# Four hand-laid instruction orders of an eight-core audio tower, laid anew

## The chip, the cores and the metric

One Trainium2 chip, eight of its cores. Each core runs the same program on its own eighth of the batch, with no traffic between cores. The metric is the device time in microseconds (us) of the slowest core, the median of several executions. On every core five engines work side by side: TensorE (PE, matrix products; PEld is its weight load), ScalarE (ACT, activations and copies), VectorE (DVE), GpSimd (POOL) and SyncE (SP, which issues the transfers). Each runs its own instructions strictly in the order in which they were written, and semaphores hold one back until another has done its part.

## What is computed

The input is 64 sequences of 375 steps with 64 channels. Cut to what matters, the reference is:

```python
h = tokenizer(x)                       # 4 dense layers with tanh, a filter of 15 taps, stride 2 -> 188 steps
h = h + attention0(layernorm(h))       # 32 heads of 2 channels, rms-normed q and k, causal softmax
h = h + experts(layernorm(h))          # gate, the best 2 of 16 experts, relu, a norm at the end
h = h + attention1(layernorm(h))       # 8 heads of 8 channels, normed q and k
h = h + half_ffn(layernorm(h))         # gelu layers for the better half of the steps, by a router

# attention1: each row keeps its 56 largest scores, the rest is masked
attn = einsum('bhnd,bhmd->bhnm', q, k) * hd ** -0.5
_, top_idx = top_k(attn, int(N * 0.3))          # N = 188, k = 56
attn = softmax(attn + mask(top_idx))
out = einsum('bhnm,bhmd->bhnd', attn, v)
```

## The kernel before

A core has eight sequences, in four pairs (numbers 0 to 3). The program is one function, `audio_tower`, that writes all instructions of all engines. Each stage is a small step function for each engine, and a step has a name such as `x:3.5` (expert 5 of unit 3) or `score:1.0` (scores of attention1, pair 1, chunk 0). The units n of the middle stages (`y0T` to `x:n`, `qk1`) are first the two sequences of pair 0 by themselves (n = 0, 1) and then pairs 1 to 3 whole (n = 2, 3, 4). Attention0 (`a`, `rows`) and the later stages go by pair (i = 0 to 3). So `x:3` holds the experts of pair 2 and leads to `heads:2` and `score:2`; attention0 of pair 3 (`rows:3`, `a:3`) and the back part of pair 0 (`y1T:0` to `ffT:0`) run beside it.

The steps, in the order in which one pair meets them:

- `tok`, `parts`, `rows`, `ra`, `rb`: tokenizer, and q and k of attention0 split into bfloat16 terms and turned (the copies `qT` and `kT` of L516 on ACT, L708 to L733 on PE). `parts:3` and `rows:3` are those of pair 3, whose attention0 is `a:3`.
- `a:i.n`: attention0, scores L756 and L765 and values L784 on PE, exponentials L1294 and L1295 on ACT.
- `y0T`, `yn0T`, `proj0`, `hn1T`, `gate`, `gT`: the chain from attention0 to the experts. PE turns, DVE norms, ACT copies: `hn1T` on ACT is L1311, `gate` on PE L844, `gexp` on ACT L1316, `gT` on PE L852 and on ACT L1321. `rc` is the root of that norm on ACT (L1485 and L1474 to L1478), taken up by DVE at L1741.
- `x:n.e`: expert e, two products on PE (L873, L874), relu and copy on ACT (L1330, L1332), a product on POOL (L1585), the way down on PE (L887, L890).
- `moeT`, `hn2T`, `qk1`, `parts1`, `heads`: norm and q, k of attention1. `heads` is L981 on PE and L1390 on ACT.
- `score:i.k`: chunk k of eight; PE L1026 and L1029, ACT copies L1397 and L1400 into `w_s`. `max:i.k` on DVE is the first maximum (`first_max`, L1986) and `exps:i.k` on ACT the exponential (L1406, L1410).
- the top-k of each chunk on DVE (`topk`, L1988 to L2004): 56 values are found eight at a time by MAX8 and MATCH_REPLACE8. It is cut into 39 *picks* for a chunk, 312 for a pair, 1248 in all. A pick has no place of its own in the order. `fill()` stands between the other DVE instructions, and the table `FILLS` says how many picks it puts there; the picks go strictly by pair and chunk.
- `un:i.k` on ACT (L1417) takes the exponential of what was not kept, once DVE has picked the chunk; `kept` on POOL subtracts; `val` is the product with v (PE L1053 to L1067, ACT copies L1425).
- `y1T`, `yn1T`, `proj1`, `h3T`, `route`, `ffz0`, `ffz1`, `ffo`, `ffT`: the back part. On ACT `y1T` is L1438, `yn1T` L1443, `h3T` L1448, `route` L1453, `gelu0` and `gelu1` L1458, `ffo` L1464. `v1` (L1081 on PE) makes the v of attention1.

The orders are four strings of step names, `PE_ORDER`, `ACT_ORDER`, `POOL_ORDER` and `DVE_ORDER` (L213 to L300), with the list `FILLS` behind them. The program walks through each string and calls the step functions. Nothing else decides the order.

Of the kernel before, what the change touches and what calls it, by code (L numbers as in the profile page):

```python
# [228 lines left out]
score:1.3 val:0.15 score:1.4 score:1.5 hn1T:3 score:1.6 rows:3.0 rows:3.1 rows:3.2 score:1.7 rows:3.3 rows:3.4
rows:3.5 val:0.16 rows:3.6 rows:3.7 y1T:0 gate:3 v0:3 yn1T:0 proj1:0 gT:3 v1:1 x:3.0 x:3.1 x:3.2 x:3.3 x:3.4 x:3.5  # L230
h3T:0 x:3.6 x:3.7 route:0 x:3.8 x:3.9 ffz0:0 x:3.10 x:3.11 ffz1:0 x:3.12 x:3.13 ffo:0 x:3.14 x:3.15 ffT:0 a:3.0
x:3.17 a:3.1 val:1.0 a:3.2 a:3.3 moeT:3 val:1.1 a:3.4 a:3.5 a:3.6 val:1.2 a:3.7 a:3.8 a:3.9 val:1.3 a:3.10 hn2T:3
a:3.11 val:1.4 a:3.12 qk1:3 a:3.13 a:3.14 a:3.15 val:1.5 a:3.16 a:3.17 val:1.6 y0T:4 val:1.7 yn0T:4 val:1.8 proj0:4
val:1.9 val:1.10 heads:2 val:1.11 hn1T:4 score:2.0 val:1.12 gate:4 score:2.1 score:2.2 score:2.3 score:2.4 score:2.5
score:2.6 gT:4 score:2.7 val:1.13 val:1.14 x:4.0 x:4.1 x:4.2 v1:2 x:4.3 x:4.4 x:4.5 val:1.15 x:4.6 x:4.7 x:4.8 x:4.9
val:1.16 x:4.10 y1T:1 x:4.11 x:4.12 x:4.13 yn1T:1 x:4.14 x:4.15 proj1:1 x:4.17 moeT:4 h3T:1 route:1 ffz0:1 ffz1:1
ffo:1 ffT:1 hn2T:4 val:2.0 qk1:4 val:2.1 val:2.2 val:2.3 val:2.4 val:2.5 val:2.6 val:2.7 heads:3 val:2.8 score:3.0
score:3.1 val:2.9 score:3.2 val:2.10 score:3.3 score:3.4 score:3.5 score:3.6 score:3.7 v1:3 val:2.11 val:2.12
val:2.13 val:2.14 spread:0 val:2.15 spread:1 val:2.16 y1T:2 yn1T:2 proj1:2 h3T:2 route:2 ffz0:2 spread:2 ffz1:2
# [1922 lines left out]
```

## Time and profile before

| | |
|---|---|
| median of 3 runs | 686.12 us (685.75 to 686.65) |
| the profiled execution | 686.91 us |
| its span, slowest core (core 7) | 685.4 us |
| PE busy | 468.7 us, 68% |
| DVE busy | 517.8 us, 76% |
| ACT busy | 432.7 us, 63% |
| POOL busy | 162.3 us, 24% |
| moved by DMA | 5.11 MB |

The span runs from the first to the last instruction; the time of the execution is 1.5 us longer. Busy shares are means over stages that differ much: DVE does little in the first 160 us and nearly all of the top-k after them, so where each engine is full has to be read by stretches of the span.

### The profile page before, as it was taken

The page shows a single profiled execution, that of the slowest core. Times are in us where ns is not written, and L with a number is a line of the kernel's source. Part 1 is how long each engine was busy: PE and PEld are TensorE (multiplying, and loading weights), DVE is VectorE, ACT ScalarE, POOL GpSimd, SP SyncE. Part 2 cuts the span into 40 slices and gives each one's busy share as a digit, 9 for nine tenths or more (in the row PEclk, how much of TensorE's full clock was granted, in tenths as well). Part 3 has the DMA queues.
Part 4 walks back from the last instruction along what each step waited for, and adds up shares of the span by engine and source line. Part 5 has one row for each costly group of instructions (what it writes and reads, how often), then busy time and mean ns, then how long its engine had stood idle before and what let it go on. Part 6 is the DMA issues. An engine that isn't in the chain of part 4 may idle for free.

```text
span 685.4 us, 14720 instructions; the slowest of 8 cores (678.1 to 685.4 us)
## 1 busy us (share of the span) xinstructions
PE 468.7 (68%) x3717; PEld 275.1 (40%) x3717; DVE 517.8 (76%) x2505; ACT 432.7 (63%) x1194; POOL 162.3 (24%) x194
## 2 busy tenths in 40 slices
PE   4478967899846899973798986497675446413145
PEld 2345544554425446542543554243353233312122
DVE  5361222346989999648999998999999999999812
ACT  2356768889886689899577878776568333211122
POOL 7000005340122471330165131073040000111100
PEclk9999869996555799985589996597556555555555
DMA  6000000000000000000000000000000000000000
GB/s 201 21 2 1 2 1 2 0 3 2 2 0 2 2 1 2 3 1 1 2 1 2 3 2 2 0 2 0 1 1 2 0 12 5 3 1 1 1 0 6
DMA packets 1758, 5.11 MB, mean 7 GB/s; under 512 B 162, under 2 KB 1038, under 8 KB 1548
## 3 DMA queue, kind: packets, MB, share of 16 engines
q1 hardware_dynamic: 1676, 4.18, 2.0%
q8 instruction: 31, 0.51, 0.3%
q14 instruction: 51, 0.42, 0.2%
...
## 4 chain that ended last, share of the span: by engine, by line
PE 31%; ACT 25%; issue 20%; DVE 19%; POOL 2%; DMA 1%; ACTq 1%; DVEq 0%; POOLq 0%; SPq 0%
DVE w_s L2003 7%; DVE m L1998 5%; PE ps_s L756 3%; ACT e_s L1410 3%; ACT squared L1485 3%; PE ps_s L873 3%; ACT w_s L1400 2%; PE ps_s L765 2%; PE ps_y L784 2%; PE ps_y L890 2%; ACT w_s L1397 2%; PE ps_vx L1067 1%; ACT w_s L1417 1%; POOL hp L1585 1%; ACT e L1294 1%
## 5 line engine op out<-in xcount | busy, mean ns | idle before, releaser
L2003 DVE MATCH_REPLACE8 w_s<-m,w_s 128x188 f32<-128x188 f32 x672 | 220.4, 336 | 0.0
L1998 DVE MAX8 m<-w_s 128x8 f32<-128x188 f32 x576 | 169.4, 340 | 0.0
L1590 POOL TENSOR_TENSOR e_s<-e_s,w_s 128x564 f32<-128x564 f32 x32 | 44.2, 1380 | 211.9 <-ACT w_s L1417 211.8
L1585 POOL TENSOR_TENSOR hp<-hrg 128x376 f32<-128x376 f32 (+1 forms) x80 | 65.1, 829 | 75.6 <-ACT hrg L1332 65.9
L873 PE MATMUL ps_s<-hn1T,pack_up 128*128 128x376 f32 (+1 forms) x160 | 62.0, 477 | 5.7 <-ACT hrg L1332 4.1
L1053 PE MATMUL ps_u<-pack_tok,e_s 128*128 128x128 f32 x64 | 24.1, 377 | 60.7 <-POOL e_s L1590 49.4
L1294 ACT ACTIVATE e<-ps_s 128x752 f32<-128x752 f32 x64 | 51.1, 798 | 18.6 <-PE ps_y L788 14.7
L1417 ACT ACTIVATE w_s<-w_s,nmax 128x188 f32<-128x188 f32 x96 | 36.6, 447 | 38.6 <-DVE w_s L2003 38.6
L1425 ACT COPY pt<-ps_u 128x380 f32<-128x380 f32 x64 | 30.1, 471 | 42.3 <-PE ps_u L1055 42.0
L1067 PE MATMUL ps_vx<-pt,vp 128*32 128x188 f32 (+2 forms) x384 | 38.6, 355 | 20.9 <-ACT pt L1425 20.7
L1330 ACT ACTIVATE hrg<-ps_s,pack_down 128x376 f32<-128x376 f32 (+1 forms) x80 | 41.6, 520 | 17.1 <-PE ps_s L874 15.6
L2003 DVE MATCH_VALUE_LOAD w_s<-m,w_s 128x8 f32 x672 | 51.8, 77 | 0.8 <-ACT e_s L1410 0.6
L756 PE MATMUL ps_s<-hidden_keys,ident_b 128*128 128x496 bf16 x128 | 44.3, 433 | 6.7 <-ACT e L1295 6.5
L1067 PEld LDWEIGHTS ps_vx<-pt,vp 128*32 128x32 f32 x384 | 31.1, 141 | 31.1 <-issue 28.7
L1410 ACT ACTIVATE e_s<-w_s,nmax 128x188 f32<-128x188 f32 x96 | 36.3, 441 | 4.6 <-ACT nmax L1406 0.4
L1053 PEld LDWEIGHTS ps_u<-pack_tok,e_s 128*128 128x128 f32 x64 | 9.2, 144 | 72.2 <-issue 70.2
L873 PEld LDWEIGHTS ps_s<-hn1T,pack_up 128*128 128x128 f32 x160 | 27.6, 207 | 23.7 <-issue 21.9
L1986 DVE MAX8 m<-w_s 128x8 f32<-128x188 f32 x96 | 27.4, 343 | 12.8 <-ACT w_s L1400 12.6
L784 PE MATMUL ps_y<-e,vp 128*32 128x188 f32 x448 | 34.1, 382 | 1.0 <-ACT y L1359 0.7
L765 PEld LDWEIGHTS ps_s<-qT,kT 15*128 15x128 bf16 x512 | 20.1, 100 | 32.9 <-issue 32.7
L1332 ACT COPY hrg<-ps_s 128x376 f32<-128x376 f32 (+1 forms) x80 | 32.8, 409 | 0.0
L890 PE MATMUL ps_y<-hp,pack_down 128*64 128x376 f32 (+1 forms) x160 | 29.1, 439 | 4.4 <-POOL hp L1585 4.2
...
## 6 DMA issues: line engine op xcount, KB each, us to landing
...
hsum<-in_rows SPq DMA_DIRECT2D x1, 2.5 KB
```

Source lines behind the costliest of these rows:

```text
L756: pe.matmul(ps_s[n % 2][:, b, 0:2 * UNIT], ident_b[:], hidden_keys[:].unsqueeze(1).broadcast_to([P, 2, UNIT]), start=True, stop=False, ski ...
L784: pe.matmul(o[32 * c:32 * c + 32, T * u:T * u + T], vp0[0][:, u, w], e0[:, n % 2, c, 0:T], start=(m == 0), stop=False, skip_group_check=True)
L873: pe.matmul(bank(e % 2)[:, c], w1e[:, e, :], hn1T_room[:, c], start=True, stop=True)
L890: pe.matmul(ps_y[r:r + D, c], w2e[:, e, :], hp[:, e % RING, c], start=(e == 1), stop=(e >= E - 2), skip_group_check=True).then_inc(*pe_f.s ...
L1067: last = pe.matmul(ps_v[32 * g:32 * g + 32, T * u + n0:T * u + n1], vp1[m][:, u, 32 * h:32 * h + 32], pt[m][:, at:at + n1 - n0], start=(j ...
L1294: act.activation(dst[:, :, :, 0:T], src[:, :, :, 0:T], ACT.Exp)
L1410: last = act.activation(e_s[:, k, t, :], w_s[:, k, t, :], ACT.Exp, bias=nmax[:, k, t:t + 1])
L1417: last = act.activation(w_s[:, k, t, :], w_s[:, k, t, :], ACT.Exp, bias=nmax[:, k, t:t + 1])
L1585: pool.tensor_tensor(hp[:, e % RING, c], hr[:, e % RING, c], hg[:, e % RING, c], ALU.mult).then_inc(*pool_f.step(f"hp{e}"))
L1590: pool.tensor_tensor(e_s[:, k], e_s[:, k], w_s[:, k], ALU.subtract).then_inc(*pool_t.step(f"kept{k}"))
L1998: dve.max(m8[:, k, t, :], w_s[:, k, t, :]).then_inc(*dve_t.step(f"k{k}r{r}m{t}"))
L2003: dve.match_replace(w_s[:, k, t, :], m8[:, k, t, :], w_s[:, k, t, :], NEG)\
```

## The change

Only the four strings and `FILLS` differ. On every engine the new string holds the same steps as the old one, each once; `FILLS` has the same number of entries and the same sum, 1248. Buffers, semaphores and instructions are untouched. Two lines of the string for ACT stand for the rest:

```diff
-exps:1.0 exps:1.1 score:1.2 rc:3 score:1.3 score:1.4 parts:3.2 exps:1.2 exps:1.3 rows:3.0 exps:1.4 rows:3.1
-score:1.5 score:1.6 rows:3.2 exps:1.5 rows:3.3 exps:1.6 rows:3.4 score:1.7 val:0.15 rows:3.5 un:1.0 exps:1.7
...
+exps:1.0 rc:3 score:1.2 parts:3.2 score:1.3 exps:1.1 score:1.4 score:1.5 exps:1.2 exps:1.3 exps:1.4 score:1.6
+exps:1.5 exps:1.6 score:1.7 val:0.15 rows:3.0 un:1.0 y1T:0 exps:1.7 rows:3.1 hn1T:3 rows:3.2 yn1T:0 rows:3.3 gexp:3
```

Three places are shown as the engine meets them. A row is the line, the operation, what it writes and reads, and the shape.

**ACT, from the last exponentials of pair 1 to the gate of `x:3`** (`hn1T` feeds the gate; `qT` and `kT` on L516 are the steps `rows:3`). Before:

```order
L1410 ACTIVATE e_s<-w_s,nmax 128x188 x3
L516 COPY qT<-ps_y 128x752
L1438 COPY y<-ps_vx 128x376
L1311 COPY hn1T<-ps_vx 64x376
L516 COPY kT<-ps_y 128x752
L1173 COPY vp<-ps_y 128x8x4x2
L1173 COPY vp<-ps_y 60x8x4x2
L1173 COPY vp<-ps_y 128x8x4x2
L1173 COPY vp<-ps_y 60x8x4x2
L1443 COPY x_room<-ps_u 128x188
L1316 ACTIVATE gs<-gs 94x4
L1321 COPY gT<-ps_vx 48x376
```

and now:

```order
L1438 COPY y<-ps_vx 128x376
L1406 ACTIVATE nmax<-m 128x3
L1410 ACTIVATE e_s<-w_s,nmax 128x188 x3
L516 COPY kT<-ps_y 128x752
L1311 COPY hn1T<-ps_vx 64x376
L516 COPY qT<-ps_y 128x752
L1443 COPY x_room<-ps_u 128x188
L516 COPY kT<-ps_y 128x752
L1316 ACTIVATE gs<-gs 94x4
L516 COPY qT<-ps_y 128x752
L516 COPY kT<-ps_y 128x752
L1321 COPY gT<-ps_vx 48x376
```

Of the eight `rows:3` copies, seven stood ahead of `hn1T` and one behind it. Now two stand ahead, four between `hn1T` and `gT`, and two behind `gT`, ahead of and among the first experts; the `vp` copies (`v0:3`) went there too.

**ACT, the gelus of pair 0 among the experts of `x:3`** (L1458 is gelu, L1417 an exponential, L1330 and L1332 are one expert). Before:

```order
L1458 ACTIVATE hidden<-ps_vx,pack_down 128x376
L1330 ACTIVATE hrg<-ps_s,pack_down 128x376
L1332 COPY hrg<-ps_s 128x376
L1330 ACTIVATE hrg<-ps_s,pack_down 128x376
L1332 COPY hrg<-ps_s 128x376
L1458 ACTIVATE hidden<-ps_u,pack_down 128x376
L1417 ACTIVATE w_s<-w_s,nmax 128x188 x3
```

and now:

```order
L1458 ACTIVATE hidden<-ps_vx,pack_down 128x376
L1330 ACTIVATE hrg<-ps_s,pack_down 128x376
L1332 COPY hrg<-ps_s 128x376
L1330 ACTIVATE hrg<-ps_s,pack_down 128x376
L1332 COPY hrg<-ps_s 128x376
L1330 ACTIVATE hrg<-ps_s,pack_down 128x376
L1332 COPY hrg<-ps_s 128x376
L1417 ACTIVATE w_s<-w_s,nmax 128x188 x3
L1330 ACTIVATE hrg<-ps_s,pack_down 128x376
L1332 COPY hrg<-ps_s 128x376
L1330 ACTIVATE hrg<-ps_s,pack_down 128x376
L1332 COPY hrg<-ps_s 128x376
```

The row that follows is the second gelu. The first gelu stood behind expert 9 and stands behind expert 2 now, and the exponential `un:1.2`, which stood ahead of both, is between them.

**ACT, ahead of the scores of pair 2** (L1390 is `heads:2`, L1397 and L1400 are `score:2`, L1485 to L1478 the root `rc:4`, L1425 copies of `val:1`, L1311 is `hn1T:4`). Before:

```order
L1485 ACTIVATE squared,lnt<-cen 94x64 x4
L1474 ACTIVATE lnt<-lnt,eps 94x4
L1476 ACTIVATE lnt<-lnt 94x4
L1478 ACTIVATE lnt<-lnt 94x4
L1425 COPY pt<-ps_u 128x380
L1390 COPY qT<-ps_s 128x752 x2
L1390 COPY kT<-ps_s 128x752 x2
L1425 COPY pt<-ps_u 60x380
L1311 COPY hn1T<-ps_vx 64x376
L1397 COPY w_s<-ps_s 128x376
L1400 COPY w_s<-ps_s 64x188 x2
```

and now:

```order
L1425 COPY pt<-ps_u 60x380
L1390 COPY qT<-ps_s 128x752 x2
L1390 COPY kT<-ps_s 128x752 x2
L1485 ACTIVATE squared,lnt<-cen 94x64 x4
L1474 ACTIVATE lnt<-lnt,eps 94x4
L1476 ACTIVATE lnt<-lnt 94x4
L1478 ACTIVATE lnt<-lnt 94x4
L1425 COPY pt<-ps_u 128x380
L1397 COPY w_s<-ps_s 128x376
L1400 COPY w_s<-ps_s 64x188 x2
L1425 COPY pt<-ps_u 60x380
L1397 COPY w_s<-ps_s 128x376
```

The root and one copy went from ahead of `heads:2` to behind it, and `hn1T` from ahead of the first chunk to behind the fourth.

On the other engines the same stretches are laid anew to match. PE takes `h3T:0`, `route:0` and `ffz0:0` of the back part between experts 2 and 3 of `x:3` (before: between 5 and 10), and `heads:2` ahead of `val:1.10` (before: behind it). DVE takes the norm `h1:3` behind the first maximum of pair 1 (before: behind the second). In the first 300 us the moves are short: `a:0.1` goes ahead of `rows:0.6` on PE, `ra:1` ahead of `a:0.3` on ACT, `rows:2.0` and `rows:2.1` ahead of `score:0.7` on PE, and steps of the tokenizer shift by one or two places. Behind `ffT:2` of pair 2 the orders of PE, ACT and POOL are the same but for `un:3.1`, one place later. Up to the first maximum of pair 1 DVE has, before and now, made exactly the 312 picks of pair 0, and up to the first maximum of pair 2 exactly the 624 of pairs 0 and 1; up to that of pair 3 it has made 870 of 936 before and 882 now.

## Rows read from the trace of the kernel before

**Rows 1.** The spans and clocks of cores, two of the eight.
```profile
core 1: 678.1 us, clock 0.729
...
core 7: 685.4 us, clock 0.726
```

**Rows 2.** Busy by stretch, core 7: PE, PEld, DVE, ACT, POOL; clock, DMA, GB/s.
```profile
302.00:340.00 38.00, 20.35 (x140) 13.72 (x140) 34.27 (x179) 28.75 (x88) 4.05 (x7) 0.54 0.00 1
340.00:420.00 80.00, 71.43 (x707) 40.59 (x706) 78.34 (x394) 63.57 (x172) 29.87 (x30) 0.91 0.01 2
420.00:520.00 100.00, 68.66 (x374) 36.85 (x370) 95.02 (x481) 72.00 (x207) 30.50 (x30) 0.69 0.00 1
520.00:650.00 130.00, 53.97 (x257) 32.43 (x255) 126.04 (x652) 40.04 (x110) 12.75 (x10) 0.50 0.01 3
```

**Rows 3.** Timeline of DVE: start, us, instruction, count, [idle before <-releaser].
```profile
285.49 0.33 DVE L2003 MATCH_REPLACE8 w_s<-m,w_s 128x188 f32<-128x188 f32 x1
297.24 0.95 DVE L1845 RECIPROCAL rec<-ps_vx 94x128 f32<-94x128 f32 x1 [11.41 <-PE ps_vx L1008]
...
301.82 0.87 DVE L1986 MAX8 m<-w_s 128x8 f32<-128x188 f32 x3 [3.11 <-ACT w_s L1400]
302.85 0.87 DVE L1986 MAX8 m<-w_s 128x8 f32<-128x188 f32 x3 [0.15 <-ACT w_s L1400]
...
309.08 0.16 DVE L1741 SCALAR_TENSOR_TENSOR lnt<-lnt 94x4 f32<-94x4 f32 x1 [0.95 <-ACT lnt L1478]
...
319.24 0.87 DVE L1986 MAX8 m<-w_s 128x8 f32<-128x188 f32 x3 [1.54 <-ACT w_s L1400]
```

**Rows 4.** DVE's waits from 301 to 649.2 us: in total, times, longest.
```profile
DVE m L1986 <- ACT w_s L1400: 8.9, 13, 3.1
DVE lnt L1741 <- ACT lnt L1478: 3.3, 8, 1.0
```

**Rows 5.** Timeline of DVE, its last pick.
```profile
648.92 0.34 DVE L2003 MATCH_REPLACE8 w_s<-m,w_s 128x188 f32<-128x188 f32 x1
```

**Rows 6.** Timeline of DVE on core 1, its first maximum of pair 1.
```profile
293.59 0.87 DVE L1986 MAX8 m<-w_s 128x8 f32<-128x188 f32 x3 [3.13 <-ACT w_s L1400]
```

**Rows 7.** Timeline of ACT from hn1T to gT of `x:3`.
```profile
329.49 0.76 ACT L516 COPY qT<-ps_y 128x752 bf16<-128x752 bf16 x1
...
330.52 0.47 ACT L1311 COPY hn1T<-ps_vx 64x376 f32<-64x376 f32 x1
...
334.85 0.55 ACT L1173 COPY vp<-ps_y 128x64 f32<-128x64 f32 x4 [2.79 <-PE ps_y L690]
...
340.48 0.47 ACT L1321 COPY gT<-ps_vx 48x376 bf16<-48x376 bf16 x1 [4.57 <-PE ps_vx L852]
```

**Rows 8.** Timeline of ACT, table loads of the gelu and of the exponential behind it.
```profile
360.68 1.28 ACT L1458 ACT_TABLE_LOAD   x1 [0.59 <-PE ps_vx L1130]
...
365.60 1.28 ACT L1417 ACT_TABLE_LOAD   x1 [0.91 <-DVE w_s L2003]
```

**Rows 9.** PE's waits from 340 to 420 us, the longest.
```profile
PE ps_s L873 <- ACT hrg L1332: 1.8, 1, 1.8
```

**Rows 10.** Timeline of ACT up to the copies of `heads:2`.
```profile
413.24 0.26 ACT L1485 ACTIVATE squared<-cen 94x64 f32<-94x64 f32 x1
...
415.27 0.48 ACT L1425 COPY pt<-ps_u 128x380 f32<-128x380 f32 x1
415.89 1.47 ACT L1390 COPY qT<-ps_s 128x752 bf16<-128x752 bf16 x2 [0.15 <-PE ps_s L981]
```

**Rows 11.** Timeline of DVE, the last pick of pair 1 and the first maximum of pair 2.
```profile
419.84 0.34 DVE L2003 MATCH_REPLACE8 w_s<-m,w_s 128x188 f32<-128x188 f32 x1
420.55 0.87 DVE L1986 MAX8 m<-w_s 128x8 f32<-128x188 f32 x3 [0.36 <-ACT w_s L1400]
```

**Rows 12.** Timeline of ACT, the same copy of h on core 1, then on core 7.
```profile
56.08 0.37 ACT L1205 COPY h<-ps_vx 94x256 f32<-94x256 f32 x1
...
59.66 0.37 ACT L1205 COPY h<-ps_vx 94x256 f32<-94x256 f32 x1 [0.87 <-PE ps_vx L664]
```

More of the change, by code:

```diff
@@ L229 @@
[L229 to L238, printed above, removed]
@@ L239 @@
[L239 removed]
+x:1.16 x:0.16 x:4.16 x:3.16 x:2.16 tok:0.0 tok:0.1 tok:0.2 wc:0.0 tok:0.3 wc:0.1 tok:0.4 tok:0.5 tok:0.12 v0:0
+tok:0.13 tok:1.0 tok:1.1 tok:1.2 tok:1.3 rows:0.0 rows:0.1 rows:0.2 rows:0.3 tok:1.4 rows:0.4 rows:0.5 a:0.0 a:0.1
+rows:0.6 rows:0.7 a:0.2 tok:1.5 a:0.3 a:0.4 a:0.5 a:0.6 tok:1.12 a:0.7 a:0.8 tok:1.13 a:0.9 a:0.10 y0T:0 tok:2.0
+a:0.11 tok:2.1 yn0T:0 a:0.12 a:0.13 tok:2.2 proj0:0 a:0.14 tok:2.3 hn1T:0 tok:2.4 gate:0 a:0.15 a:0.16 tok:2.5
@@ new lines @@
+a:2.16 val:0.12 a:2.17 heads:1 y0T:3 val:0.13 yn0T:3 score:1.0 val:0.14 score:1.1 proj0:3 score:1.2 score:1.3
+val:0.15 score:1.4 hn1T:3 rows:3.0 score:1.5 score:1.6 score:1.7 val:0.16 rows:3.1 y1T:0 rows:3.2 gate:3 yn1T:0
+rows:3.3 proj1:0 rows:3.4 rows:3.5 gT:3 rows:3.6 v1:1 x:3.0 x:3.1 rows:3.7 x:3.2 h3T:0 v0:3 route:0 ffz0:0 x:3.3
+x:3.4 x:3.5 ffz1:0 x:3.6 x:3.7 x:3.8 x:3.9 ffo:0 x:3.10 ffT:0 x:3.11 x:3.12 x:3.13 val:1.0 x:3.14 x:3.15 val:1.1
+a:3.0 x:3.17 val:1.2 moeT:3 a:3.1 a:3.2 a:3.3 val:1.3 a:3.4 a:3.5 val:1.4 a:3.6 a:3.7 val:1.5 a:3.8 a:3.9 a:3.10
@@ new lines @@
+hn2T:3 a:3.11 qk1:3 a:3.12 a:3.13 a:3.14 val:1.6 a:3.15 a:3.16 val:1.7 a:3.17 y0T:4 val:1.8 yn0T:4 val:1.9 proj0:4
+heads:2 val:1.10 score:2.0 score:2.1 val:1.11 score:2.2 val:1.12 score:2.3 hn1T:4 score:2.4 score:2.5 gate:4
+score:2.6 val:1.13 score:2.7 gT:4 v1:2 val:1.14 x:4.0 x:4.1 val:1.15 x:4.2 x:4.3 val:1.16 x:4.4 x:4.5 y1T:1 x:4.6
+x:4.7 yn1T:1 x:4.8 x:4.9 proj1:1 x:4.10 x:4.11 x:4.12 x:4.13 x:4.14 x:4.15 h3T:1 x:4.17 route:1 ffz0:1 moeT:4 ffz1:1
+ffo:1 ffT:1 val:2.0 val:2.1 val:2.2 hn2T:4 val:2.3 qk1:4 val:2.4 val:2.5 val:2.6 val:2.7 val:2.8 val:2.9 heads:3
@@ L240 @@
+val:2.10 score:3.0 score:3.1 val:2.11 score:3.2 score:3.3 score:3.4 score:3.5 score:3.6 val:2.12 score:3.7 v1:3
+val:2.13 val:2.14 spread:0 val:2.15 spread:1 val:2.16 y1T:2 yn1T:2 proj1:2 h3T:2 route:2 ffz0:2 ffz1:2 spread:2
 ffo:2 ffT:2 val:3.0 val:3.1 val:3.2 val:3.3 val:3.4 val:3.5 val:3.6 val:3.7 val:3.8 val:3.9 val:3.10 val:3.11
@@ L273 @@
-parts1:3.0 val:2.4 val:2.5 parts1:3.1 val:2.6 parts1:3.2 val:2.7 heads:3 un:2.5 val:2.8 score:3.0 val:2.9 score:3.1
-score:3.2 exps:3.0 score:3.3 score:3.4 exps:3.1 score:3.5 exps:3.2 exps:3.3 val:2.10 exps:3.4 val:2.11 exps:3.5
-un:2.6 score:3.6 val:2.12 val:2.13 exps:3.6 un:2.7 score:3.7 val:2.14 val:2.15 exps:3.7 v1:3 y1T:2 yn1T:2 rr:2
-un:3.0 h3T:2 route:2 gelu0:2 gelu1:2 ffo:2 ffT:2 val:3.0 un:3.1 val:3.1 val:3.2 val:3.3 un:3.2 val:3.4 val:3.5
+x:0.2 x:0.3 yn0T:1 x:0.4 parts:1.2 x:0.5 tok:2.5 x:0.6 rc:1 x:0.7 x:0.8 rows:1.0 x:0.9 hn1T:1 ra:2 x:0.10 x:0.11
@@ L277 @@
+score:3.6 val:2.12 exps:3.5 exps:3.6 val:2.13 un:2.7 score:3.7 val:2.14 exps:3.7 val:2.15 v1:3 y1T:2 yn1T:2 rr:2
+un:3.0 h3T:2 route:2 gelu0:2 gelu1:2 ffo:2 ffT:2 val:3.0 val:3.1 un:3.1 val:3.2 val:3.3 un:3.2 val:3.4 val:3.5
 un:3.3 val:3.6 val:3.7 un:3.4 val:3.8 val:3.9 un:3.5 val:3.10 val:3.11 un:3.6 val:3.12 val:3.13 un:3.7 val:3.14
```

94 lines of the change are left out of this document (45 added, 49 removed), and 14 rows, old and new, of the table FILLS.

## The prediction

> **What bounds the kernel now.** I first read the cores. They differ by 7 us, from 678.1 to 685.4, and the slowest sets the time [rows 1]. Then busy time by stretch [rows 2]. From 420 to 650 us DVE is busy 221.1 of 230 us, PE 122.6 and ACT 112.0. From 340 to 420 us two engines are nearly full, DVE with 78.3 and PE with 71.4 of 80. Only from 302 to 340 us does DVE lose 3.7 us of 38. So behind 302 us the kernel is bound by DVE's top-k.
>
> DVE's timeline says what DVE waits for. The last pick of pair 0 begins at 285.49, and then DVE has nothing to pick until pair 1's scores come: it idles 11.41 and 3.11 us, and the first maximum of pair 1 begins at 301.82 [rows 3]. From there to the last pick at 648.92 [rows 5] are 347.1 us. In them DVE idles 12.2 us in two kinds of wait, 8.9 for scores (the 3.11 included) and 3.3 for a root on ACT [rows 4]. Behind the last pick come 36 us of a tail (685.4 less 649.3) whose order does not change.
>
> Core 1 has the same shape. Its first maximum of pair 1 begins at 293.59 [rows 6] and its span is 678.1, which leaves 384.5 us; on core 7 it is 685.4 less 301.82 = 383.6 us. So the time is **the moment of that first maximum plus 384 us**, and the spread of the cores arises ahead of it. It does so early: the same copy begins at 56.08 us on core 1 and at 59.66 on core 7 [rows 12], 3.6 of the 8.2 us.
>
> There is a second point of that kind. The order lets DVE run out of picks of pair 1 just when pair 2's scores come: the last pick begins at 419.84, the first maximum of pair 2 at 420.55 behind 0.36 us of idle [rows 11]. DVE meets both chains there, its own work and the supply of scores by PE and ACT. The later of the two sets the time. At pair 3's first maximum 66 picks are still left before the change and 54 after it, so a late score costs nothing there.
>
> **The change, part by part.** Nothing is added or removed in the source: same steps, same picks, same buffers, no transfer moved. All cost is in what waits for what. Behind the last pick nothing changes, 0 us.
>
> *Ahead of the first maximum of pair 1.* Each step here shifts by a place or two. The one I can price is `ra:1`, which goes ahead of one exponential of attention0, so that the chain behind it can begin one instruction of ACT earlier; a large one such as the L516 copy takes 0.76 us [rows 7]. DVE is not the bound there, as its 11.41 and 3.11 us of idle show. I take **-0.8 us**. The ends are the 3.6 us by which two cores with one order already differ at one point [rows 12], to either side.
>
> *DVE behind it, pair 1.* Three waits stand here: 0.95 us for the root, 0.15 and 1.54 for scores [rows 3], 2.6 us. The root now stands directly behind one exponential step instead of behind two and a chunk of scores, and DVE makes its input one maximum earlier: the 0.95 goes. The 1.54 us came while ACT made `qT` and `kT` copies between the scores of chunks 3 to 6; these are now behind the last chunk, so I let that wait shrink to a third. Sum: about **-2.0 us**, ends 0 and -2.6. With the first term DVE reaches the end of its picks of pair 1 **2.8 us** earlier.
>
> *Supply of pair 2, start of the experts.* `hn1T` was copied at 330.52 [rows 7], long after its input, behind seven copies of L516. One of them takes 0.66 us, from 329.49 to the next start at 330.15. Now two stand ahead: five fewer, 3.3 us. Some of it is lost, since PE must still deliver the scores that ACT now takes sooner. I take **-2.5 us**, ends 0 and -3.3. The copies fill the idle 2.79 and 4.57 us of ACT behind `hn1T` [rows 7], where they cost nothing. Two copies and the `vp` copies (0.55) now stand behind `gT`, 1.9 us. ACT is idle for 16.4 us of the 80 that follow [rows 2], which hides a part; I take less than half, **+0.8 us**, ends 0 and +1.9.
>
> *Table loads among the experts.* ACT needs one table for gelu and another for the exponential. Before, the pair of gelus costs a load of 1.28 us, and the exponential behind it another of 1.28 us [rows 8]. Now an exponential stands between the two gelus: gelu, exponential, gelu, exponential, four loads instead of two. PE waited once for ACT in this stretch, 1.8 us, just behind the load at 365.60 [rows 9], and not behind the other. So of two more loads I charge one such wait: **+1.8 us**, ends 0 (ACT is idle 16.4 of the 80 us, rows 2) and 4.1, both loads with the 0.59 and 0.91 us of idle ahead of them [rows 8]. The Trainium skill ("ScalarE: Activation LUTs", section "What ACT_TABLE_LOAD costs") speaks against this move: it adds a drain of about 1.38 us to each load, about 2.66 us a switch, so that two more are some 5.3 us. The trace confirms the 1.28 us; a drain has no row of its own, and the idle of 0.59 and 0.91 us is all that could hold it. By the page the sum below would come out 3.5 us higher, near 687.5.
>
> *Supply of pair 2, its end.* The root `rc:4` (from 413.24 to 415.27) and a copy of 0.48 us go behind `heads:2` on ACT, and PE's `val:1.10` too; ACT had waited only 0.15 us for PE there [rows 10]. At most 2.5 us, at least 0; I take about half, **-1.4 us**.
>
> Supply: -0.8 -2.5 +0.8 +1.8 -1.4 = **-2.1 us**. DVE: **-2.8 us**. The later one counts, -2.1. For the rest of pair 2 and pair 3 I leave DVE's waits as they are: some places get better, `exps:2.0` goes behind the second chunk, `un:1.7` and `un:2.3` later. The profiled execution, 686.91, would become 684.8; the median of the runs is 0.8 below it, 686.12, and so the forecast is **684.0 us**.
>
> **The rivals.**
>
> *The experts of pair 2 come late: slower.* For it: PE is at 71.4 of 80 us in 340 to 420 [rows 2], DVE has no pick left at 420, and every us of delay there is a us of time. Both new loads with their idle cost 4.1, the moved copies 1.9. `h3T`, `route` and `ffz0` follow each other on PE with one or no expert between, each behind a copy on ACT; three such hand-overs at the 0.6 us of rows 8 make 1.8. Together 7.8, against -0.8, -2.5 and -1.4: +3.1, so **689.2 us**. It decides as soon as PE waits for `hrg` in `x:3` by more than about 5 us instead of 1.8. Against it: ACT has 16.4 us of idle there. The rule on table loads of the Trainium skill (the page and section named above) belongs to this rival and would push the same way; the rows alone carry its price here.
>
> *Supply stays, gain in DVE hidden: no change.* DVE arrives earlier at pair 2 and waits there longer for scores that come at the old moment, because the start gained is lost on the way to `heads:2`. Only -0.8 or less is left: **685.6 us**.
>
> *The start moves.* The cores lie 8 us apart at pair 1's first maximum with the same order [rows 3, 6]. Small shifts in the first 100 us could put core 7 and its like where core 1 is, or push them by as much as the 3.6 us of rows 12. That gives 684.0 less 3.6 = **680.4**, or **687.6**. For it: the spread itself. Against: the slowest of eight cores counts, and it gets faster only if all late cores do.
>
> That the change does not do what it says is excluded by the orders themselves.
>
> **Chances.** Forecast 0.40, late experts 0.24, hidden 0.16, start earlier 0.10, start later 0.10. What a measurement of this kernel can tell from no change is 0.2%, 1.4 us. Faster than 684.75: most of the forecast's own case (0.34), the early start (0.10), a little of the hidden one (0.02), 0.46. Within 684.75 to 687.49: the rest of the forecast's (0.06), 0.14 of the hidden one and 0.02 of the late start, 0.22. Slower: 0.24 and 0.08, 0.32. Cases of both signs hold most of the chance; the forecast's own range is 682.5 to 685.5. The range goes from 680.0, just past the early start, to 689.5, just past the late experts; the ends of the unknown costs beyond it (DVE with all 12.2 us of idle gone, or a start 3.6 us later on top of late experts) are left out as less than 2 in 10.
>
> **What would show it.** Right, if on the slowest core: the first maximum of pair 1 begins near 301.0; DVE's waits from there to 326 us fall from 2.6 to under 1 us; `hn1T` of `x:3` on ACT comes at about 327 and the first expert some 2.5 us earlier; `x:3` shows four table loads and one more PE wait of 1 to 2 us; the first maximum of pair 2 comes at about 418.4; DVE's waits for L1400 behind it stay near 5 us. It is wrong in its main step if the first maximum of pair 2 comes no earlier than 420.5 or the span less the first maximum of pair 1 is not below 383; wrong in its frame if the time moves though neither point does.

## The result: 679.32 us, and the profile after

The changed kernel takes 679.32 us (median of 4 runs, 677.02 to 680.28), against 686.38 us before in the same comparison. The ratio is 0.9886, 95% interval 0.9852 to 0.9920: 1.1% faster, 7.1 us. Run again in another job it took 677.42 us against 687.59, ratio 0.9859 (0.9834 to 0.9884), 10.2 us. The forecast was 684.0, and its range ended at 680.0.

The cores of the profiled execution, to be read beside [rows 1]; the slowest is now core 4:

```profile
core 1: 675.1 us, clock 0.740
...
core 4: 678.1 us, clock 0.743
...
core 7: 676.4 us, clock 0.740
```

DVE's timeline on core 4 at the two meeting points and at the last pick (start, us, instruction, idle before):

```profile
294.92 0.95 DVE L1845 RECIPROCAL rec<-ps_vx 94x128 f32<-94x128 f32 x1 [12.79 <-PE ps_vx L1008]
...
299.52 0.87 DVE L1986 MAX8 m<-w_s 128x8 f32<-128x188 f32 x3 [3.12 <-ACT w_s L1400]
...
302.43 0.09 DVE L2003 MATCH_VALUE_LOAD w_s<-m,w_s 128x8 f32 x1 [0.68 <-ACT e_s L1410]
...
307.72 0.61 DVE L1986 MAX8 m<-w_s 128x8 f32<-128x188 f32 x2 [0.23 <-ACT w_s L1400]
...
316.58 0.87 DVE L1986 MAX8 m<-w_s 128x8 f32<-128x188 f32 x3 [0.45 <-ACT w_s L1400]
...
416.82 1.62 DVE L1986 MAX8 m<-w_s 128x8 f32<-128x188 f32 x6
...
641.64 0.33 DVE L2003 MATCH_REPLACE8 w_s<-m,w_s 128x188 f32<-128x188 f32 x1
```

These rows answer to [rows 3, 5, 11]. The reader sees three differences, slowest core against slowest core. The first maximum of pair 1 begins at 299.52 instead of 301.82, -2.3 us. From it to the first maximum of pair 2 are 117.3 us instead of 118.7, -1.4. From there to the last pick are 224.8 us instead of 228.4, -3.6. Sum -7.3, which is the difference of the spans, 678.1 against 685.4. The last two stretches are the same within 0.3 us on nearly every core of one kernel (117.0 to 117.3 and 224.8 to 225.1 here), so they can be read off a single profile; three of the eight cores before had 229.5 to 229.8 in the last one, a second value. A single wait makes it: on these three DVE stands at the gate of `x:4` until PE has made its input, and on the other five it does not. Core 1 from 412 to 642 us (in total, times, longest):

```profile
DVE lg L1874 <- PE ps_vx L844: 1.7, 1, 1.7
```

Why PE is late there on some cores only, no run tells.

The moment of pair 1's first maximum is not fixed like the two stretches: it lay between 293.59 and 301.82 on the cores before and lies between 295.85 and 299.52 now.

At pair 2 no idle stands ahead of the maximum any more: ACT had the scores ready at 416.02 (415.39 and 0.63, the first row below), and DVE came 0.8 us later with its own picks. DVE's waits behind that point, first before on core 7 (420.5 to 649.2 us), then in the changed kernel on core 4 (416.8 to 641.9):

```profile
415.39 0.63 ACT L1400 COPY w_s<-ps_s 64x188 f32<-64x188 f32 x2
```

```profile
DVE m L1986 <- ACT w_s L1400: 3.6, 9, 1.1
DVE lnt L1741 <- ACT lnt L1478: 1.6, 4, 0.5
DVE hrg L2046 <- PE ps_s L1123: 1.4, 2, 0.8
```

```profile
DVE hrg L2046 <- PE ps_s L1123: 1.2, 2, 0.7
DVE w_s L2003 <- ACT e_s L1410: 0.9, 1, 0.9
DVE m L1986 <- ACT w_s L1400: 0.7, 2, 0.4
DVE lg L1874 <- PE ps_vx L844: 0.5, 1, 0.5
```

The root waits at L1741, 1.6 us, are gone and the waits for scores went from 3.6 to 0.7; two new waits, 0.9 and 0.5 us, give 1.4 of it back, while DVE's busy time in the stretch hardly differs, 220.8 us before and 220.5 now. This is where most of the unforeseen gain lies.

ACT of core 4, which answers to [rows 7, 8]:

```profile
325.03 0.47 ACT L1311 COPY hn1T<-ps_vx 64x376 f32<-64x376 f32 x1
...
334.53 0.47 ACT L1321 COPY gT<-ps_vx 48x376 bf16<-48x376 bf16 x1
...
347.12 1.28 ACT L1458 ACT_TABLE_LOAD   x1
348.42 0.58 ACT L1458 ACTIVATE hidden<-ps_vx,pack_down 128x376 f32<-128x376 f32 x1
...
351.77 0.48 ACT L1332 COPY hrg<-ps_s 128x376 f32<-128x376 f32 x1
352.27 1.28 ACT L1417 ACT_TABLE_LOAD   x1
353.57 0.79 ACT L1417 ACTIVATE w_s<-w_s,nmax 128x188 f32<-128x188 f32 x2
```

`hn1T` comes 25.5 us behind the first maximum of pair 1, where it was 28.7: -3.2 us. The two loads of these rows and two more, at 356.38 and 362.96, are the four that the order implied. The three that no wait precedes stand between neighbours that leave them about 1.32 us, and PE's wait for `hrg` is 1.1 us in all, less than the 1.8 of [rows 9].

PE from the first to the last product of L873 in `x:3`, the kernel before on core 7 and the changed one on core 4 (columns as in [rows 2]):

```profile
343.72:370.22 26.50, 24.54 (x92) 10.51 (x92) 26.16 (x138) 20.33 (x48) 15.11 (x16) 0.92 0.00 1
```

```profile
338.00:367.60 29.60, 27.23 (x110) 12.44 (x110) 29.50 (x156) 25.56 (x59) 17.57 (x19) 0.90 0.00 1
```

Behind pair 1's first maximum the first expert now starts 3.4 us earlier (38.5 against 41.9 us) and the last one only 0.3 us (68.1 against 68.4). The experts' stretch grew by 3.1 us. Of these, 2.7 are busy time of PE, most of it steps that stand among the experts only now (`rows:3.7`, `v0:3`, `val:1.0`); PE's idle time there grew by only 0.4 us.

### The profile page after: what moved, and what is told of

Same layout as the page of the kernel before. It is cut to its first block, busy times and chain, and to the rows that moved or that the text cites. A ratio compares the mean times of both kernels' runs of the same rounds, so it can differ in the third digit from the quotient of the medians.

```text
span 678.1 us, 14722 instructions; the slowest of 8 cores (674.5 to 678.1 us)
## 1 busy us (share of the span) xinstructions
PE 462.6 (68%) x3717; PEld 273.2 (40%) x3717; DVE 517.7 (76%) x2505; ACT 435.8 (64%) x1196; POOL 162.1 (24%) x194
## 2 busy tenths in 40 slices
DMA packets 1758, 5.11 MB, mean 8 GB/s; under 512 B 162, under 2 KB 1038, under 8 KB 1548
## 4 chain that ended last, share of the span: by engine, by line
PE 30%; DVE 22%; issue 22%; ACT 21%; POOL 3%; DMA 1%; ACTq 1%; DVEq 0%; POOLq 0%; SPq 0%
DVE w_s L2003 9%; DVE m L1998 6%; ACT e_s L1410 3%; PE ps_s L873 3%; PE ps_s L756 2%; PE ps_y L890 2%; ACT w_s L1417 2%; ACT squared L1485 2%; POOL hp L1585 2%; PE ps_y L784 1%; ACT w_s L1400 1%; PE ps_s L765 1%; DVE m L1986 1%; PE ps_vx L1067 1%; ACT e L1294 1%
## 5 line engine op out<-in xcount | busy, mean ns | idle before, releaser
L873 PE MATMUL ps_s<-hn1T,pack_up 128*128 128x376 f32 (+1 forms) x160 | 63.4, 486 | 8.6 <-ACT hrg L1332 7.1
L1417 ACT ACTIVATE w_s<-w_s,nmax 128x188 f32<-128x188 f32 x96 | 36.4, 446 | 36.1 <-DVE w_s L2003 35.9
L1425 ACT COPY pt<-ps_u 128x380 f32<-128x380 f32 x64 | 30.1, 471 | 42.6 <-PE ps_u L1055 42.3
L1330 ACT ACTIVATE hrg<-ps_s,pack_down 128x376 f32<-128x376 f32 (+1 forms) x80 | 41.8, 523 | 15.0 <-PE ps_s L874 13.8
L756 PE MATMUL ps_s<-hidden_keys,ident_b 128*128 128x496 bf16 x128 | 41.8, 411 | 7.2 <-ACT e L1295 5.8
L873 PEld LDWEIGHTS ps_s<-hn1T,pack_up 128*128 128x128 f32 x160 | 28.3, 213 | 24.9 <-issue 23.4
L1332 ACT COPY hrg<-ps_s 128x376 f32<-128x376 f32 (+1 forms) x80 | 32.8, 410 | 0.0
L784 PE MATMUL ps_y<-e,vp 128*32 128x188 f32 x448 | 31.6, 357 | 0.4 <-ACT e L1295 0.4
```

Of the source, the lines that this page charges most:

```text
L756: pe.matmul(ps_s[n % 2][:, b, 0:2 * UNIT], ident_b[:], hidden_keys[:].unsqueeze(1).broadcast_to([P, 2, UNIT]), start=True, stop=False, ski ...
L873: pe.matmul(bank(e % 2)[:, c], w1e[:, e, :], hn1T_room[:, c], start=True, stop=True)
L1330: act.activation(hr[:, e % RING, c], bank(e % 2)[:, c], ACT.Relu, bias=b1e[:, e:e + 1])\
L1417: last = act.activation(w_s[:, k, t, :], w_s[:, k, t, :], ACT.Exp, bias=nmax[:, k, t:t + 1])
```

## The experiments

All orders are strings of the same steps, so they can be cut and joined wherever both kernels have done the same set of steps. Two cuts serve on all engines: ahead of `heads:1` (on DVE ahead of the first maximum of pair 1, 312 picks made) and ahead of `heads:2` (on DVE behind the first maximum of pair 2, 624 picks made). They give three parts, called start, middle and end. All ratios are to the kernel before on the same chip, whose median in these jobs was 687.0 to 687.6. Since the slowest of eight cores scatters by several us from run to run, the mean span over all cores and runs is given too: 682.1 to 682.7 for the kernel before, 674.8 and 674.0 for the changed one in its two jobs. *Pair 1 to 2* and *pair 2 to last pick* are the two fixed stretches, 118.7 and 228.4 us before, 117.2 and 225.0 now.

**e1, the new start alone.**

```diff
 PE_ORDER, ACT_ORDER    cut ahead of heads:1        and behind val:1.9
 POOL_ORDER             cut ahead of kept:1.0       and behind kept:1.7
 DVE_ORDER, FILLS       cut ahead of max:1.0        and behind max:2.0
-e1  old   old   old        -e2  old old old        -e3  old old old
+e1  new   old   old        +e2  old new old        +e3  old old new
-e6  old   old   old        -e7  old old old
+e6  old   new   new        +e7  new new old
```

> The new orders of all engines up to heads:1, kept:1.0 and the first maximum of pair 1, the old ones behind. Theory (three independent parts): the first maximum of pair 1 begins at 296 to 299.5 on all cores, the stretch behind it stays at 383 to 385 us, so about 2.3 us less than before in all, 683.5 to 684.5. Rival (the start is only another draw of the early clock and the gain sits behind it): the slowest core's first maximum stays at 301 to 302, time 685.5 to 686.5.

683.74 us, ratio 0.9951 (0.9931 to 0.9971), mean span 680.1, so -2.5 us. First maximum of pair 1 at 295.56 to 299.81. Pair 1 to 2 took 118.3 and pair 2 to last pick 229.7 us. The start alone is worth 2.5 us of mean span, three times the price in the prediction, although all eight cores have the second value of the last stretch, with the 1.7 us wait at L1874.

**e2, the new middle alone** (cuts as above).

> The new orders only between the first maximum of pair 1 and the first maximum of pair 2 (heads:1 to val:1.9 and parts1:2.2). Theory: pair 1 to pair 2 shrinks from 118.7 to about 117.2 us, the rest as before: 684.5 to 685. Rival (the two points hang together, pair 2's scores come late once the old order follows): no gain, 686 or more.

687.52 us, ratio 1.0007 (0.9986 to 1.0027), mean span 682.4. Pair 1 to 2 took 118.4 to 119.5 us. No gain: the rival held.

**e3, the new end alone** (cuts as above).

> The new orders only behind heads:2 and the first maximum of pair 2. Theory: from the first maximum of pair 2 to the last pick the time falls from 228.4 to 225.0 us, and the kernel by 3.4 us to 682.5 to 683.5, since DVE has more picks to make while ACT works out a root and the scores of pair 3 come. Rival (the gain there needs the middle, where DVE comes late enough for the scores to be waiting): 685 to 686.

686.92 us, ratio 1.0001 (0.9980 to 1.0022), mean span 682.6. Pair 2 to last pick took 224.9 to 225.4 us on six cores (227.0 on two), as the theory said, but pair 1 to 2 took 121.5 to 122.1, 3.3 us more than before, and ate the gain. So the parts do not add. DVE's waits on core 4, from 298 to 420 us:

```profile
DVE lnt L1741 <- ACT lnt L1478: 5.4, 4, 4.1
DVE m L1986 <- ACT w_s L1400: 5.3, 4, 3.1
```

DVE stands 4.1 us at one root. The new end takes the root `rc:4` behind `heads:2` on ACT; the old middle has only 7 picks for DVE to do behind the centring `h1:4` that feeds it, and 12 more behind the root, ahead of the maximum.

**e6 and e7, pairs of parts; e5, the changed kernel in the same job.**

> The changed kernel once more, in the same job as the next three, so that they are compared with it on one chip. Expected 679 to 681, with pair 1 to pair 2 in 117.2 us and pair 2 to the last pick in 225.0 to 225.4 on every core, and the first maximum of pair 1 at 295.5 to 299.5.

677.42 us, ratio 0.9859 (0.9834 to 0.9884), mean span 674.0; stretches 117.2 and 225.0; first maximum of pair 1 at 293.45 to 298.75, somewhat earlier than expected.

> Old orders up to the first maximum of pair 1, new ones behind. Theory (middle and end only pay together, because the picks laid behind h1:4 and the order at heads:2 fit each other): pair 1 to pair 2 in 117.2 us, not the 119.2 of the middle alone nor the 121.8 of the end alone, pair 2 to the last pick in 225 to 225.4, so about 5 us less than before: 681.5 to 683. Rival (the new start is needed as well, by the granted clock it leaves behind): 119 us or more in the first stretch, time over 684.

682.59 us, ratio 0.9920 (0.9899 to 0.9942), mean span 677.3, so -4.8 us. Pair 1 to 2 took 116.5 to 117.3 us. Pair 2 to last pick took 224.7 to 225.1 on four cores and 226.3 to 226.8 on the other four, on which pair 1 to 2 was the shorter, 116.5 to 116.8. This is a second value again, from a wait for PE at another place, L1938; core 0 from 416.9 to 643.6 us:

```profile
DVE yn L1938 <- PE ps_vx L918: 1.7, 1, 1.7
```

The two parts that gave nothing one by one give 5 us together.

> New orders up to the first maximum of pair 2, old ones behind. Theory: the start's gain (2.5 us of mean span) and at most 0.5 us more, since the old order behind keeps a root wait and several score waits: 683 to 684.5, pair 2 to the last pick at 228.4 to 229.7. Rival (middle and end are not linked, the earlier lack of gain was the old start): 681 to 682.

685.65 us, ratio 0.9965 (0.9949 to 0.9982), mean span 680.7, less than the start alone brought. Pair 1 to 2 took 119.4 to 119.8 us, pair 2 to last pick 228.7 to 229.2. The theory's side, though its bounds missed too: there is less gain than the start gives alone.

**e9, the knot between middle and end.** e3 with one edit of the list:

```diff
-9, 1, 1, 7, 1, 1, 12,      # ahead of h1:4, behind its steps, ahead of max:2.0
+9, 1, 1, 18, 1, 1, 1,
```

> e3 (new orders behind the first maximum of pair 2, old before) with one change of FILLS: eleven of the twelve picks that the old list puts ahead of the first maximum of pair 2 go behind the centring of h1:4 (18 instead of 7 there, 1 instead of 12 ahead of the maximum). Theory (the old middle and the new end clash only because rc:4 now comes behind heads:2 and DVE stands 4.2 us at its result with picks still in hand): DVE's longest wait at L1741 falls from 4.2 to about 1 us, pair 1 to pair 2 from 121.8 to about 118.6 us, pair 2 to the last pick stays at 225.2, mean span about 3.2 us below e3's, time 683 to 684.5. Rival (the scores of pair 2 come late in e3 for another reason): the wait moves to the first maximum of pair 2 and the stretch stays at 121 to 122 us.

684.95 us, ratio 0.9967 (0.9948 to 0.9986), mean span 679.4, against 682.6 for e3: -3.2 us for eleven picks moved by a few steps. Pair 1 to 2 took 119.1 us on nearly all cores. The same view as for e3:

```profile
DVE m L1986 <- ACT w_s L1400: 5.5, 5, 3.1
DVE lnt L1741 <- ACT lnt L1478: 2.3, 4, 0.9
```

The longest root wait fell from 4.1 to 0.9 us and nothing took its place: 2.8 of the 3.3 us that e3 had lost in this stretch are back. This is the clash of e3, shown.

**e10, the new list under the old orders, in the end part.**

```diff
 FILLS = before's up to the back part of pair 1
-    26, 1, 6, 1, 1, 0, 1, 1, 1, 4, 1, 1, 1, 1, 1, 11, 1, 1, 22, 5, 1, 1, 59, 2, 0, 5, ...
+    20, 1, 8, 1, 1, 5, 1, 1, 1, 11, 1, 1, 1, 1, 1, 8, 1, 1, 27, 5, 1, 1, 61, 3, 10, 1, ...
```

> The kernel before with only the list FILLS changed, from the back part of pair 1 on: the new numbers there, with five picks instead of 28 ahead of mx:4 so that the sum holds. All orders are the old ones. Theory (the end's gain is 1.6 us of root waits, which picks behind each centring cover, and 2.9 us of score waits, which need the orders of ACT and PE): pair 2 to the last pick falls from 228.4 to 226.8 or so, mean span 1 to 1.6 us lower, time near 685.5. Rival A (FILLS alone does it all): 225 us. Rival B (the picks only shift the waits): 228 to 229.

690.84 us, ratio 1.0051 (1.0029 to 1.0074), mean span 686.3, +3.6 us. (The list is the new one but for one number, 5 where it has 28, so that the sum holds.) All three expectations were wrong: pair 2 to last pick took 232.6 to 233.3 us, 4 more than before. One row of DVE on core 0 and two of ACT show where most of it lies:

```profile
534.92 0.87 DVE L1986 MAX8 m<-w_s 128x8 f32<-128x188 f32 x3 [5.11 <-ACT w_s L1400]
```

```profile
529.65 0.21 ACT L1406 ACTIVATE nmax<-m 128x3 f32<-128x3 f32 x1 [1.76 <-DVE m L1986]
...
533.82 0.47 ACT L1397 COPY w_s<-ps_s 128x376 f32<-128x376 f32 x1 [1.65 <-POOL e_s L1590]
```

DVE stood 5.11 us at chunk 6 of pair 3. The new numbers put 17 picks ahead of the maximum of chunk 5, where the old ones had 4, and one ahead of that of chunk 6, where they had 30. The old order of ACT has `exps:3.5`, which needs the maximum of chunk 5, ahead of `score:3.6`. So ACT waited for DVE, copied the scores of chunk 6 late, and DVE waited for ACT.

**e16, the reverse: the old numbers under the new orders, from the back part of pair 1 to pair 3's first maximum.**

```diff
-    20, 1, 8, 1, 1, 28, 1, 1, 1, 11, 1, 1, 1, 1, 1, 8, 1, 1, 27, 5, 1, 1, 61,
+    26, 1, 6, 1, 1, 33, 1, 1, 1, 4, 1, 1, 1, 1, 1, 11, 1, 1, 22, 5, 1, 1, 61,
```

> The changed kernel with the old numbers of FILLS between the back part of pair 1 and the first maximum of pair 3 (picks behind the centrings 6, 4 and 11 instead of 8, 11 and 8; the sum is kept ahead of mx:4). All orders and everything else new. Theory (of the 3.4 us that the end gained, the root waits on ACT are 1.2 to 1.6 and hang on these picks): root waits of 1 to 2 us come back at L1741 behind pair 2's first maximum, pair 2 to the last pick 226 to 227 us instead of 225.0, mean span 1 to 1.6 us above the changed kernel's. Rival (the orders of ACT removed these waits, not the picks): 225.0, no change.

682.75 us, ratio 0.9930 (0.9905 to 0.9955), mean span 677.9, 3 to 4 us above the changed kernel. Pair 2 to last pick took 228.2 to 228.3 us on six cores, so the whole gain of the end was gone. Two root waits of core 1:

```profile
459.73 0.16 DVE L1741 SCALAR_TENSOR_TENSOR lnt<-lnt 94x4 f32<-94x4 f32 x1 [0.49 <-ACT lnt L1478]
...
476.90 0.16 DVE L1741 SCALAR_TENSOR_TENSOR lnt<-lnt 94x4 f32<-94x4 f32 x1 [1.71 <-ACT lnt L1478]
```

They are 2.2 us. The waits for scores did not come back (0.7 us). DVE's busy time from the first maximum to the last pick grew as well, from 220.2 us in the changed kernel to 222.0, and two instructions account for it. Core 1, DVE and then POOL:

```profile
456.39 1.10 DVE L1753 SCALAR_TENSOR_TENSOR cen<-lnt,h 94x256 f32<-94x256 f32 x1
...
483.85 1.47 DVE L1959 SCALAR_TENSOR_TENSOR hn<-cen,lnt 94x256 f32<-94x256 f32 x1
```

```profile
456.24 0.98 POOL L1585 TENSOR_TENSOR hp<-hrg 128x376 f32<-128x376 f32 x1
...
483.66 1.38 POOL L1590 TENSOR_TENSOR e_s<-e_s,w_s 128x564 f32<-128x564 f32 x1 [14.06 <-ACT w_s L1417]
```

In the changed kernel (core 4) the same two took 0.40 and 0.41 us, at moments at which POOL was idle. Here each began some 0.2 us behind the start of an instruction of POOL and ended 0.3 us behind its end. So the numbers also decide which instructions of DVE meet POOL's.

**e4 and e8, the table loads.** e4 takes the exponential out from between the gelus, e8 brings the first gelu to the second. Each has two loads fewer, and each moves a step for it.

```diff
 e4, ACT_ORDER
-gelu0:0 x:3.3 x:3.4 x:3.5 un:1.2 x:3.6 x:3.7 gelu1:0
+gelu0:0 x:3.3 x:3.4 x:3.5 x:3.6 x:3.7 gelu1:0 un:1.2
 e8, ACT_ORDER
-gelu0:0 x:3.3 x:3.4 x:3.5 un:1.2 x:3.6 x:3.7 gelu1:0
+x:3.3 x:3.4 x:3.5 un:1.2 x:3.6 x:3.7 gelu0:0 gelu1:0
```

> The changed kernel with un:1.2 on ACT moved behind the second gelu of pair 0, so that two table loads (2.6 us of ACT) fall away. Theory (pair 2 now begins when DVE has done its picks, the scores are there 0.8 us earlier): within 0.3 us of the changed kernel, 679 to 680, and the scores of pair 2 are ready 1 to 3 us earlier. Rival (the loads are on the path): 1.3 to 3.6 us faster, 676 to 678. It may also be slower if un:1.2 comes too late for val:1.

684.89 us, ratio 0.9956 (0.9940 to 0.9973), mean span 680.1: over 5 us *slower* than the changed kernel, pair 1 to 2 at 121.5 to 122.6 us. PE's longest wait on core 0 among the experts (340 to 370 us), and what it did to ACT:

```profile
PE ps_y L890 <- POOL hp L1585: 5.0, 1, 5.0
```

```profile
361.04 0.42 ACT L1464 ACTIVATE x_room<-ps_vx,pack_down 128x188 f32<-128x188 f32 x1 [4.79 <-PE ps_vx L1138]
```

POOL has `kept:1.2` ahead of expert 6 in its own order. It waits there for `un:1.2`, so a later exponential on ACT holds the experts on POOL, PE behind them and ACT behind PE.

> The changed kernel with the first gelu of pair 0 on ACT moved from behind expert 2 to directly ahead of the second one; un:1.2 stays where it is, so POOL is not held. Two table loads (2.6 us of ACT) fall away. Theory (loads hidden, DVE's picks set pair 2's start): within 0.5 us of the changed kernel of this job, pair 1 to pair 2 in 117.2 us. Rival (loads on the path, as the prediction charged them, 1.8 us): 1 to 2 us faster and 115.4 to 116.2 us.

679.21 us, ratio 0.9869 (0.9845 to 0.9894), mean span 674.6. Its interval and that of e5 overlap in the most part. Pair 1 to 2 took 116.6 to 116.9 us, 0.5 less than in e5, and pair 2 to last pick 225.1 to 225.5 on seven cores, some 0.3 to 0.4 more. Two loads, 2.6 us of ACT, are worth 0.5 us among the experts (the last product of L873 came 67.5 to 67.6 us behind the first maximum instead of 68.0 to 68.1) and nothing that the time shows.

**e11 to e15, inside the start.** e11 has the new orders up to `x:1.0` alone, e12 from there to the first maximum of pair 1. e13 has only the moves ahead of 75 us, e14 and e15 one each:

```diff
 e13: PE_ORDER
-x:4.16 x:0.16 x:1.16 ... a:0.0 rows:0.6 rows:0.7 a:0.1
+x:1.16 x:0.16 x:4.16 ... a:0.0 a:0.1 rows:0.6 rows:0.7
 e13 (and e14: a:0.1 alone, on PE too; e15: ra:1 alone): ACT_ORDER
-a:0.0 rows:0.6 a:0.1 a:0.2 tok:1.5 a:0.3 ra:1
+a:0.0 a:0.1 rows:0.6 a:0.2 tok:1.5 ra:1 a:0.3
```

> The kernel before with the new orders up to x:1.0 alone (DVE: up to the first maximum of pair 0, where nothing differs). Theory (the start's gain comes from the moves ahead of the first experts, which bring PE's clock up at the same moment on all cores): the first maximum of pair 0 at 157 to 159 on all cores instead of 155.8 to 162.5, mean span near e1's, 2 us below before. Rival (the gain is in the second half, heads and rows of pairs 1 and 2): no change, 687.

685.04 us, ratio 0.9968 (0.9951 to 0.9984), mean span 680.6, first maximum of pair 0 at 156.1 to 159.0. The theory held.

> The kernel before with the new orders from x:1.0 to the first maximum of pair 1 alone. Theory of the first half: no change beyond 0.5 us of mean span. Rival: 2 us less, and the first maximum of pair 1 less that of pair 0 falls from 138.5 (mean of before) to 137 or less.

686.02 us, ratio 0.9995 (0.9975 to 1.0015), mean span 681.7. Neither half of a us nor 2: some 1.0 of mean span, and the stretch between the two first maxima did not shrink (139.9 us in the mean of the profiled cores). Inconclusive for the small rest.

> The kernel before with only the three moves that stand ahead of 75 us: the first five steps of PE in the new order, a:0.1 ahead of rows:0.6 on PE and ACT, ra:1 ahead of a:0.3 on ACT. Theory (these keep the granted clock of PE from falling at 65 to 75 us): mean span 1.5 to 2 us below before, near e11; first maximum of pair 0 at 156 to 159, not up to 162.5. Rival (the moves at 75 to 125 us, tok, rows:1, parts:1, hn1T:1, make it): no change, 687.

684.97 us, ratio 0.9962 (0.9946 to 0.9978), mean span 680.7, against 680.6 for e11. First maximum of pair 0 at 154.6 to 158.7. The early moves carry the first half.

> The kernel before with a:0.1 ahead of rows:0.6 on PE and ACT and nothing else. Theory of this move: ACT gets its exponentials of attention0 one step earlier and the chain to gT:0 with them, 0.5 to 2 us of mean span. Rival (it is ra:1): within 0.5 us.

685.99 us, ratio 0.9975 (0.9962 to 0.9989), mean span 682.3, so -0.2 us: by the mean span the rival held, though the slowest core gained 1.4 us (687.38 to 685.99).

> The kernel before with ra:1 ahead of a:0.3 on ACT and nothing else, the move that the prediction priced at 0.8 us. If the price is right: 0.5 to 1 us of mean span. Rival (it is a:0.1): within 0.5 us.

686.26 us, ratio 0.9980 (0.9963 to 0.9997), mean span 681.7: -0.9 us, near the price in the prediction. e13 gave 1.9, more than the two moves by themselves; its third move, the order of PE's first five steps, has no run of its own. The granted clock shows more than these sums. Columns as in [rows 2]; first core 7 of the kernel before, then core 7 of e13:

```profile
65.00:70.00 5.00, 3.92 (x55) 2.29 (x56) 0.58 (x2) 2.90 (x7) 0.00 (x0) 0.80 0.01 3
70.00:75.00 5.00, 5.00 (x34) 2.31 (x34) 0.00 (x0) 2.69 (x6) 0.00 (x0) 0.52 0.00 0
```

```profile
65.00:70.00 5.00, 5.00 (x97) 3.05 (x90) 0.00 (x0) 3.41 (x8) 0.00 (x0) 1.00 0.02 3
70.00:75.00 5.00, 5.00 (x75) 3.08 (x77) 0.84 (x2) 4.56 (x11) 0.61 (x1) 1.00 0.00 0
```

Before, PE is not wholly busy from 65 to 70 us and its granted clock falls, to 0.52 in the next slice: 34 matrix products in 5 us instead of 75. From 65 to 75 us the clock was below 0.9 on five of eight cores before, on five of e14, on one of e15 and on none of e11 and e13. In the kernel before, the five cores with the fall are those that come late to the first maximum of pair 0, at 161.3 to 162.5 us, and the other three come at 155.8 to 156.8. Some 3 us of this lie ahead of the fall: the copy of [rows 12] came at 59.4 to 59.7 on the five and at 56.1 to 56.9 on the three. In e13 seven cores have that copy just as late, 58.8 to 59.7, keep the clock and come at 157.0 to 158.7. So a late core gained nearly 4 us there, with the moves and without the fall.

The profiles of all runs, taken together, say which move goes with the clock. Count the cores whose copy begins at 58.5 us or later. With the old orders up to 75 us (the kernel before, e2, e3, e6, e9, e10, e12) 36 of 38 such cores have a clock below 0.9 from 65 to 75 us. With the new ones (the changed kernel twice, e1, e4, e7, e8, e16) it is 1 of 35. With `a:0.1` alone (e14) it is 4 of 4, with `ra:1` alone (e15) 1 of 7. So it is `ra:1` that goes with the clock of the late cores.

The cores with an early copy are another matter. In the first profile of the changed kernel the clock was below 0.9 on six cores, five of them early ones. Core 1, then core 3, which had the copy late and kept the clock:

```profile
55.87 0.37 ACT L1205 COPY h<-ps_vx 94x256 f32<-94x256 f32 x1
```

```profile
58.85 0.37 ACT L1205 COPY h<-ps_vx 94x256 f32<-94x256 f32 x1 [0.87 <-PE ps_vx L664]
```

The five came to the first maximum of pair 0 at 157.8 to 158.6, no earlier than the two cores that kept the clock, 157.3 and 158.9; they lost their lead of 3 us. So the new start does not hold the clock up on every core. Why the copy comes early on some cores, and why `ra:1` alone gives only 0.9 us of mean span, stays open.

## Why the prediction was wrong, point by point

The frame held. The time is the moment of pair 1's first maximum plus stretches that hardly differ from core to core, DVE's picks bound the kernel behind that moment, and pair 2's scores and DVE's picks meet. The step that failed is the last one of the sum: "For the rest of pair 2 and pair 3 I leave DVE's waits as they are."

- **Rest of pairs 2 and 3, forecast 0, measured -3.6 us.** The trace before had the two waits in it, 3.6 us for scores and 1.6 for roots, on the engine that bounds the kernel. Both the orders and the list behind them had changed; behind three centrings there are 8, 11 and 8 picks instead of 6, 4 and 11. With the old numbers under the new orders (e16) the stretch is 3.3 us longer, by root waits and by two instructions held behind POOL, while the waits for scores stay away. With the new numbers under the old orders (e10) it is 4 us longer than before. So the gain needs both, and neither gives a part of it alone. The text had priced the same kind of wait at pair 1 and did not go on.
- **Start, forecast -0.8 us, measured -2.3 on the slowest core and -2.5 in mean span (e1).** The move that was priced, `ra:1`, gave 0.9 (e15). The others were taken as nothing, and three moves that look like one place each gave 1.9 together (e13). On the late cores the granted clock goes with `ra:1`, as told above; how much of the gain is the clock's is not shown.
- **DVE's waits in pair 1, forecast -2.0 us: -1.3 in the stretch that the prediction names.** Of 0.95, 0.15 and 1.54 us [rows 3] 0.68, 0.23 and 0.45 are left, 1.4 us and not under 1. (A wait of 0.47 us just behind that stretch, at 326.09, is gone as well.) Over the whole way to pair 2 DVE gained less still: its picks were done 118.4 us behind the first maximum before (420.55 less 0.36 and 301.82) and 117.3 now, -1.1.
- **`hn1T` earlier by 2.5 us: -3.2 us**, and the first expert on PE came 3.4 us earlier behind the first maximum (338.00 less 299.52, against 343.72 less 301.82).
- **Among the experts, +0.8 for copies and +1.8 for table loads: 3.1 us in sum, from another cause.** The last expert came only 0.3 us earlier. Most of the 3.1 us is work of PE itself that moved there, which the sum had at nothing. The four loads came, but e8 puts two of them at 0.5 us of the stretch and at nothing in the time. The Trainium skill's 2.66 us for a switch ("ScalarE: Activation LUTs", section "What ACT_TABLE_LOAD costs") would have made it 5.3: the trace has 1.28 us for the load and 1.32 us from the end of one neighbour's work to the start of the next (351.77 plus 0.48, the load at 352.27, the exponential at 353.57). Here the rows decide against it.
- **Pair 1 to pair 2, forecast -1.3 us (supply, start left out): -1.4.** The size came out by luck, the setter was wrong. The supply gained 2.1 us on core 4 (scores ready 116.5 us behind the first maximum, 118.6 before): 3.4 ahead of the experts and 1.8 behind the last one (forecast 1.4), less the 3.1 among them. So it was 0.8 us ahead, and DVE's own picks set the moment; they gained 1.1 us where the text had 2.0. One term was too small and the other too large. By e2 and e3 this is also no sum of independent terms.
- **The rivals.** Late experts came in part, the 3.1 us above, but not by the sign that the text gave: PE waited less for `hrg`, 1.1 us. An earlier start and a shorter way behind them outweighed it. The start that moves was the nearest to what happened, and it happened on top of the forecast, not instead. None of the cases let two of them add, which is why the range ended at 680.0.

What stays open: the remaining half of a us or so of the start (e12), the part of the clock in the start's gain, and how the -3.6 us of the last stretch divide among single moves, since e6, e10 and e16 change many of them at once.
